# Layer 3 of an MoE, attention, MoE kernel: each expert adds its weighted rows to the output in DRAM

## The diff under test

`Yd3`, the tail and the gathers by output row go. All four shared groups and the bias matmuls (`bt`, `bi`) run in the prelude, and each output block, with all but the experts in it, is stored to `out` ("base"). For each expert, GpSimd gathers the rows of `out` that it will add to (`sums`, into `G`), VectorE's eviction computes weight times result plus `G`, and GpSimd scatters the block back to `out`. An expert's `sums` wait for all five scatters of the expert before. Padding has a row number out of bounds, and is neither read nor written. The rows' weights are stored behind the rows in `zd3`, which is now declared as float32 and 15 elements wider, and are gathered with them. The space of `R` becomes two more weight slots (six in turn), five `G` buffers and two more eviction buffers (four). The first matmul always has 512 columns; one branch covers the fourth and the fifth block.

```diff
+        deep = [l3.take([P, DC, D], BF16) for _ in range(2)]
+        G = [l3.take([P, D], F32) for _ in range(5)]
+        Ys3 = Ys + [l3.take([P, D], F32) for _ in range(2)]
+        assert l3.off <= R0 + 16 * 4 * D
...
-                if load_x:
-                    piece(j - 1)
+                piece(j - 1)
                 if j >= 1:
...
+                for n, it in enumerate(pieces):
+                    seq.append(it)
+                    if n % 2 == 0 and n // 2 < nch:
+                        seq.append(("bt", n // 2))
+                    elif n // 2 < nch:
+                        seq.append(("bi", n // 2))
+                if len(pieces) % 2 and len(pieces) // 2 < nch:
+                    seq.append(("bi", len(pieces) // 2))
+                for j in range((len(pieces) + 1) // 2, nch):
...
-                if rest:
-                    seq.append(("gt", rest[e], 0))
                 for b in range(4):
                     if e + 1 < NE:
                         seq.append(("gt", main[e + 1], b))
-                    seq.append(("m2", i, b))
+                    if rest and b == 2:
+                        seq.append(("gt", rest[e], 0))
+                    if not rest or b < 3:
+                        seq.append(("m2", i, b))
                 if rest:
-                    seq.append(("m1", rest[e]))
-                    seq.append(("m2", rest[e], 0))
+                    seq += [("m2", i, 3), ("m1", rest[e]), ("m2", rest[e], 0)]
...
+                        elif b == 3:
+                            r5 = i + 1
+                            pe.reg_load(cnt, nint[0:1, subs[i][0]:subs[i][0] + 1])
+                            pe.wait_ge(*turned(tseq[("gt", r5, 0)]))
+                            with pe.If_lt(cnt, 3 * P + 1):
+                                skipped(pe).then_inc(*m2d.up_all([(ps, i, 3, 0), (ps, i, 3, 1)]))
+                                skipped(pe).then_inc(*m1d.up_all([(ps, r5, dh) for dh in range(8)]))
+                                skipped(pe).then_inc(*m2d.up_all([(ps, r5, 0, 0), (ps, r5, 0, 1)]))
                             with pe.Else():
-                                mm2(pe, i, [b], True)
+                                mm2(pe, i, [3], True)
+                                with pe.If_lt(cnt, 4 * P + 1):
+                                    skipped(pe).then_inc(*m1d.again(8))
+                                    skipped(pe).then_inc(*m2d.again(2))
+                                with pe.Else():
+                                    mm1(pe, r5, 1, True)
+                                    mm2(pe, r5, [0], True)
...
+                            s.copy(wcs[:, b0 + b:b0 + b + 1],
+                                   xrow[home(i, b)][:, D // 2 + r:D // 2 + r + 1])
...
-                        if yb >= 2:
-                            v.wait_ge(*yst[yb % 2].at((ps, yb - 2)))
+                        if yb >= nys:
+                            done = yst if load_x else ost
+                            v.wait_ge(*done[yb % nys].at((ps, yb - nys)))
+                        if not load_x:
+                            v.wait_ge(*og[home(i, b)].at((ps, i)))
                         for n in range(2):
                             q = yseq[it + (n,)]
+                            half = slice(512 * n, 512 * n + 512)
                             v.wait_ge(*m2d.at((ps, i, b, n)))
-                            v.tensor_copy(Ys[yb % 2][:, 512 * n:512 * n + 512],
-                                          ybank[q % 3]).then_inc(*yev.up((ps, q)))
+                            if load_x:
+                                v.tensor_copy(yt[yb % nys][:, half], ybank[q % 3]).then_inc(*yev.up((ps, q)))
+                            else:
+                                k5 = subs[i][1] + b
+                                v.scalar_tensor_tensor(out=yt[yb % nys][:, half], in0=ybank[q % 3],
+                                                       scalar=wcs[:, k5:k5 + 1], in1=G[home(i, b)][:, half],
+                                                       op0=ALU.mult, op1=ALU.add).then_inc(*yev.up((ps, q)))
                     elif k == "bi":
                         j = it[1]
                         w = cn[j]
...
+                    late = [j for j in ofin if j // 4 == ng - 1]
+                    for j in ofin:
+                        if j == late[0]:
+                            load_wb(sy, (ps, 1, 1))
+                        sy.wait_ge(*yev.at((ps, yseq[("bi", j, 1)])))
+                        sy.wait_ge(*yev.at((ps, yseq[("s2", j // 4, j % 4, 1)])))
+                        sy.dma_start(out[P * j:P * (j + 1), :], R[:, j, :]).then_inc(*outs.up("base", 16))
+                    load_wb(sy, (ps, 1, 2))
+                    sy.wait_ge(*outs.at("base"))
+                    for r in range(2, NE):
+                        if r not in DIRECT:
+                            load_wb(sy, (ps, r, 1))
+                            load_wb(sy, (ps, r, 2))
+                    for i in (nsub - 2, nsub - 1):
+                        for b in range(subs[i][2]):
+                            yb = ybn[(i, b)]
+                            sy.wait_ge(*ost[yb % nys].at((ps, yb)))
+                    return
...
+                def sums(i):
+
+                    _, b0, nb = subs[i]
                     for b in range(nb):
                         h = home(i, b)
-                        before = [q for q in range(i) if subs[q][2] == nb]
-                        if before:
-                            g.wait_ge(*tdn.at((ps, tseq[("gt", before[-1], b)])))
-                        if split and (nb == 1 or b == 3):
-                            with g.If_lt(cnt, (4 * P if nb == 1 else 3 * P) + 1):
-                                g.indirect_dma_start(xg[h][0:16, :], None, zd, bass.IndirectOffsetOnAxis(
-                                    ap=idx[0:16, b0 + b:b0 + b + 1], axis=0)).then_inc(*gx[h].up((ps, i), 16))
-                            with g.Else():
-                                g.indirect_dma_start(xg[h], None, zd, bass.IndirectOffsetOnAxis(
-                                    ap=idx[:, b0 + b:b0 + b + 1], axis=0)).then_inc(*gx[h].again(16))
-                        else:
-                            g.indirect_dma_start(xg[h], None, zd, bass.IndirectOffsetOnAxis(
-                                ap=idx[:, b0 + b:b0 + b + 1], axis=0)).then_inc(*gx[h].up((ps, i), 16))
+                        g.indirect_dma_start(G[h], None, out, bass.IndirectOffsetOnAxis(
+                            ap=oidx[:, b0 + b:b0 + b + 1], axis=0), bounds_check=last_row, oob_is_err=False
+                            ).then_inc(*og[h].up((ps, i), 16))
+
+                def scatter(i, b):
+                    yb = ybn[(i, b)]
+                    b0 = subs[i][1]
+                    g.wait_ge(*yev.at((ps, yseq[("m2", i, b, 1)])))
+                    g.indirect_dma_start(out, bass.IndirectOffsetOnAxis(
+                        ap=oidx[:, b0 + b:b0 + b + 1], axis=0), yt[yb % nys], None,
+                        bounds_check=last_row, oob_is_err=False).then_inc(*ost[yb % nys].up((ps, yb), 16))
...
+                    gather(main[0], four)
+                    gather(rest[0], [0])
+                    gather(main[1], four)
+                    g.wait_ge(*odr.at(ps))
+                    g.wait_ge(*outs.at("base"))
+                    for e in range(NE):
+                        i, k = main[e], rest[e]
+                        if e:
+                            for p, b in [(main[e - 1], b) for b in four] + [(rest[e - 1], 0)]:
+                                yb = ybn[(p, b)]
+                                g.wait_ge(*ost[yb % nys].at((ps, yb)))
+                        sums(i)
+                        sums(k)
+                        if e + 2 in DIRECT:
+                            issue_w(g, (ps, e + 2, 2), eW2[e + 2])
+                        if e + 3 in DIRECT:
+                            issue_w(g, (ps, e + 3, 1), eW1[e + 3])
+                        for b in four:
+                            if e + 2 < NE:
+                                gather(main[e + 2], [b])
+                            if b == 3 and e + 1 < NE:
+                                gather(rest[e + 1], [0])
+                            scatter(i, b)
+                        scatter(k, 0)
...
-        def tail(groups, late):
-
...
-                    if it[0] == "c":
...
-                            v.scalar_tensor_tensor(out=R[:, j, :], in0=Yg[n % NG], scalar=w3[:, q, j:j + 1],
-                                                   in1=R[:, j, :], op0=ALU.mult, op1=ALU.add)
...
+        for m in (1, 2):
+            new_unit(("p3", 0, m))
+        turn = [slot[units[("p3", r, m)]] for r in ("s",) for m in (1, 2)] + [4, 5]
+        turn += [slot[units[("p3", 0, m)]] for m in (1, 2)]
+        for r in range(1, NE):
+            for m in (1, 2):
+                new_unit(("p3", r, m), turn[(2 * r + m - 3) % 6])
...
```

(107 more changed lines are left out.)

292 lines of the change are left out of this document (115 added, 177 removed).

## What the kernel has to compute

```python
def ffn(x):                       # x: rows x 1024, E = 15 experts, K = 3, H = 1024
    shared = relu(x @ sW1 + sb1) @ sW2 + sb2
    probs = softmax(x @ router_W + router_b)
    top_p, top_i = top_k(probs, 3)
    cw = zeros(n, 15); cw[row, top_i] = top_p
    h = relu(einsum('nd,edh->neh', x, eW1) + eb1)
    ye = einsum('neh,ehd->ned', h, eW2) + eb2
    return shared + einsum('ned,ne->nd', ye, cw)

x = x + 0.5 * ffn(layernorm(x))                 # layer 1
x = x + local_attention(layernorm(x))           # layer 2, window of 32 to either side
x = x + 0.5 * ffn(layernorm(x))                 # layer 3
```

## The kernel as it stood

| | |
|---|---|
| time, median of 3 (lowest, highest) | 2058.29 us (2034.68, 2084.9) |
| span of the profiled execution, slowest core | 2033.9 us |
| TensorE, VectorE, ScalarE, GpSimd busy | 81%, 34%, 37%, 22% |
| DMA, 1400 to 1900 us | 220 GB/s |
| TensorE busy, 1400 to 1500 us | 93.66 us of 100 |
| TensorE busy, 1950 to 2000 us | 37.65 us of 50 |
| tail: 128 first shared matmuls, 128 second | 30.9 us, 28.3 us |
| tail: 48 weighted adds on VectorE | 61.6 us |

### Its profile

One profiled execution on the slowest core, in us unless ns is written; L12 is line 12 of the kernel. 1 busy time (PEld: TensorE's weight loads), 2 busy tenths in 40 slices (PEclk: granted clock), 3 DMA queues, 4 the chain that ended last, 5 costly groups with the idle time before them and its releaser, 6 DMA issues. The chain is left out here.

```text
span 2033.9 us, 30226 instructions; the slowest of 8 cores (2011.0 to 2033.9 us)
## 1 busy us (share of the span) xinstructions
PE 1652.7 (81%) x10299; PEld 834.9 (41%) x10299; DVE 699.5 (34%) x1323; ACT 749.0 (37%) x1490; POOL 446.2 (22%) x427
## 2 busy tenths in 40 slices
PE   1778979997999871687999998589989979898791
PEld 0434434443444331444545553434444435444340
DVE  4283112111211125445554343472222212122267
ACT  2512322222223211356777666412433334333220
POOL 1002111111111103244543344002121111110163
PEclk9898989999999895898999997799999989999895
DMA  9997999999999989369987889974888796978598
GB/s 246 227 123 143 200 195 238 183 200 190 233 180 210 188 185 221 121 114 150 149 145 111 100 105 191 176 97 158 264 182 270 236 230 210 210 247 168 191 334 296
DMA packets 129130, 387.35 MB, mean 190 GB/s; under 512 B 11093, under 2 KB 11349, under 8 KB 124856
## 3 DMA queue, kind: packets, MB, share of 16 engines
q0 software_dynamic: 94944, 221.39, 63.7%
q1 hardware_dynamic: 31816, 154.94, 21.1%
q10 hardware_dynamic: 2192, 8.65, 1.4%
HBM read 431.80 MB, written 138.02 MB: 280 GB/s over the span
## 5 line engine op out<-in xcount | busy, mean ns | idle before, releaser
L525 PE MATMUL bk<-m,m 128*128 128x512 bf16 (+2 forms) x2112 | 431.9, 366 | 32.9 <-issue 19.9
L542 PE MATMUL bk<-m,m 128*128 128x512 bf16 x1888 | 443.8, 389 | 17.0 <-DVE m L987 13.5
L987 DVE COPY m<-bk 128x512 f32<-128x512 f32 x270 | 181.3, 689 | 458.9 <-PE bk L542 291.0
L525 PEld LDWEIGHTS bk<-m,m 128*128 128x128 bf16 x2112 | 200.5, 100 | 253.9 <-issue 59.1
L542 PEld LDWEIGHTS bk<-m,m 128*128 128x128 bf16 x1888 | 183.4, 100 | 229.9 <-issue 46.2
L678 ACT ACTIVATE m<-bk,m 128x512 bf16<-128x512 f32 (+1 forms) x264 | 173.9, 660 | 276.1 <-PE bk L525 275.3
L746 ACT COPY m<-bk 128x1024 bf16<-128x1024 bf16 x135 | 135.0, 1014 | 335.0 <-PE bk L652 335.0
L1067 POOL DMA_INDIRECT m<-zd,m x105 | 101.5, 967 | 430.0 <-PE bk L652 238.1
L996 DVE TENSOR_TENSOR m<-bk,m 128x512 f32<-128x512 f32 (+1 forms) x66 | 42.2, 686 | 379.5 <-PE bk L668 379.5
L1391 PE MATMUL bk<-m,m 128*128 128x256 bf16 (+1 forms) x1088 | 134.4, 280 | 30.5 <-ACT m L1527 14.9
L1663 POOL TENSOR_TENSOR m<-m,m 128x768 bf16<-128x768 bf16 x64 | 105.3, 1645 | 191.3 <-DVE m L1640 191.3
(11 more groups left out here) (169 smaller groups left out, 1674.5 us busy)
## 6 DMA issues: line engine op xcount, KB each, us to landing
m<-eW POOLq DMA_DIRECT2D x38, 2048.0 KB, 30.6
Yd<-m SPq DMA_DIRECT2D x135, 512.0 KB, 8.1
m<-wb SPq DMA_DIRECT2D x30, 2048.0 KB, 12.8
wb<-eW POOLq DMA_DIRECT2D x72, 512.0 KB, 10.8
m<-x ACTq DMA_DIRECT2D x4, 2048.0 KB, 23.1
zd<-m SPq DMA_DIRECT2D x32, 256.0 KB, 10.2
wb<-eW POOLq DMA_DIRECT2D x4, 2048.0 KB, 66.2
out<-m SPq DMA_DIRECT2D x16, 512.0 KB, 6.8
```

Of the source, the lines that this page charges most:

```text
L525: mm = pe.matmul(bank[2 + n % 2][:, 0:w], wt[:, c, dh * P:(dh + 1) * P], XT[:, c, 0:w] if subs[i][2] == 4 else XT5[:, c, :], start=(c == 0 ...
L542: mm = pe.matmul(ybank[q % 3], H[:, c, b * P:b * P + P], wt[:, c, 512 * n:512 * n + 512], start=(c == 0), stop=(c == DC - 1))
L987: v.tensor_copy(Ys[yb % 2][:, 512 * n:512 * n + 512], ybank[q % 3]).then_inc(*yev.up((ps, q)))
```

## On the chip

Slower: a run takes 2.1% more time than it did.

| | before | after |
|---|---|---|
| time, median of 4 | 2047.57 us | 2089.73 us |
| lowest, highest | 2034.68, 2084.9 us | 2073.32, 2101.08 us |
| ratio, after to before | | 1.0209 (95%: 1.0114 to 1.0303) |
| profiled execution, slowest core | 2033.9 us (core 1) | 2071.8 us (core 6) |
| HBM, read and written | 431.80 and 138.02 MB | 441.75 and 138.15 MB |

The change makes the kernel 2.1% slower; the interval, 1.1% to 3.0%, leaves open whether it is more or less than 2%. In some executions the cores of one die are granted a lower TensorE clock and take longer, and the ratios leave these out. Three stretches of layer 3 tell where. The prelude is counted from the first store of normalized rows to the first expert matmul; the experts' stretch from there to the start of the last one; the tail from there to the end of the core's program.

The account below looks back on a forecast made before the run. TensorE was taken to set the pace while experts run, with a tail after them. 2058 - 109 + 8 + 37 + 75 = 2069 us, lowered to 2060 as the load may partly overlap the scatters; range 1985 to 2115.

Parts of the forecast that it names:

- The weight loads ahead of the scatters: Experts 1, 5, 8, 11: scatters issued behind a weight load on the same queue; some 19 us stall each, about 75.
- How the loads cost: At experts 1, 5, 8, 11 GpSimd waits for a weight slot before any scatter: chain about 38 us, 19 hidden.
- Rival, the chain of scatter, wait and gather at every expert: Chain also shows at the other eleven experts, some 6 us each: 2135 us; no chance of its own given.
- Shared groups in the prelude: Two shared groups, 256 matmuls, 59 us, move from tail to prelude; 22 us hide in TensorE's idle time, 37 stay.
- Bias matmuls only move: Bias matmuls move without adding or removing time; no term in the sum.
- Wide first matmuls against fewer branches: Experts with few rows: wider first matmuls cost about what the removed branches give back.
- Tail: After the last expert block: some 109 us removed, about 8 us coming back as the last scatter.

## Review

### Why the time came out in the range, and which steps missed

The tail behind the experts became 107.8 us shorter, but the experts' stretch (from the first to the last expert matmul of layer 3) became 76.9 us longer and the prelude (from the first store of normalized rows to the first expert matmul) 66.1. The main cause of the loss is that the float32 weight loads of four experts stand ahead of the scatters on GpSimd's queue: without these loads the stretch fell by 68.4 us, and the kernel went from 2.1% slower than before to 1.0% faster. It had been forecast. The time (2089.73 us, where 2060 was forecast with 1985 to 2115) lies inside the range, but the range was wide, the forecast leaned to no change, and the kernel is slower. The median before had been 2058 us and is 2047.57 with one more run, so the sum of the forecast, 2069 us, would have been 2059; nearly all that it lacks is in the prelude.

**The weight loads ahead of the scatters: the cause and the size right.** Before, nothing in an expert waited for another expert's results. Now an expert's eviction needs the sums that the expert before has scattered, and both transfers go through the queue on which the weights of experts 4, 8, 11 and 14 are loaded. The forecast was 75 us. With those loads left out, and nothing in their place, the stretch fell from 583.9 to 515.5 us, and the ratio to the kernel before went from 1.0209 to 0.9902. With other weights loaded in their place by SyncE's queue the ratio was 0.9865, and the median core took 2001.3 and 2001.5 us, as long as without any load (1997.9 to 2012.5) and 50 us less than after the change. That tells against the rival that the loads cost their bandwidth wherever they are issued; the substitutes had half the bytes (bfloat16 in place of float32), so it does not exclude a small part of it. The kernel before was not run without its loads; its second matmuls waited only 2.8 us for evictions in the stretch on core 6, so the 68.4 us are set against its 76.9 as an estimate.

**How the loads cost was half right.** The forecast charged four experts (1, 5, 8, 11) with 19 us each, as GpSimd waits for a slot before it issues any scatter. The size is that, for each pair of experts in which a weight is loaded: on core 6 the four pairs (1 and 2, 5 and 6, 8 and 9, 11 and 12) take 75.4 us more than without the loads, from the gather of one expert's sums to the next one's. But the loss falls on both experts of a pair: experts 1 and 2 take 43.2 and 43.1 us, expert 3 takes 33.1, and TensorE begins experts 3 and 4 at 42.5 and 45.6 us after the expert before, where without the loads it was 29.6 and 35.4. The second expert of each pair has its load issued right behind the sums, at no wait, but its first scatter then takes 28.43 us (expert 2, core 6); the prediction did not look at this load. As the four eviction buffers come back only with their scatters, the fifth block waits too: 137.7 us of VectorE's waits on core 6 after the change, none there without the loads. The gathers of rows stand behind the loads as well: TensorE waited 22.5 us for them on core 6 (16.7 on core 5, 4.0 on core 1), and not at all without the loads. With the loads issued when their slot was free, the first of the pair fell to 24.5 us, the second rose to 57.4, and the stretch fell by 21 us: most of the loss stays with the time that the loads hold the queue, not with the slot wait.

**Rival, the chain of scatter, wait and gather at every expert: not the main cause.** Without the loads the chain is still there at all fourteen hand-overs, and the stretch is 8.5 us above the 507.0 of before. It fits for the most part behind the next expert's first matmuls: TensorE's second matmuls wait 9.0 us for evictions on core 6 and 14.0 on core 1, where it was 2.8 and 3.4 before. That holds for the median core; two cores had 548 and 563 us, and why isn't settled.

**Shared groups in the prelude: the number right, its reason not.** The forecast was 59 us of matmuls, 22 of them hidden in TensorE's idle time, 37 us left. Without those two groups the prelude took 141.8 us, against 178.1 with them: 36.3 us. But the hidden 22 us were read from a window, 1250 to 1300 us, of which 31 us lie ahead of the first store of normalized rows (1281 us), from which the prelude is counted here. TensorE's idle time in the whole prelude on core 1 went only from 29.0 us before to 24.8 after, while its busy time rose by 70.1 us: next to nothing was hidden. The 36.3 us came out because without the groups TensorE idled 38.4 us there, 13.6 more, and was granted a clock of 0.79 in place of 0.93, with the bias matmuls taking 6.5 us longer. That the number agrees with 37 is partly luck.

**"Bias matmuls only move": the step that failed.** The forecast put them at nothing in the prelude. Without the 32 bias matmuls, their additions and the transposes of their weights the prelude took 159.2 us, 18.9 less. They did leave the experts' stretch (12.7 us of TensorE's busy time there on core 6), but the stretch did not get shorter by it: with the weight loads left out it is still 8.5 us longer than before. The two prices don't add up to the prelude's growth: 66.1 - 36.3 - 18.9 = 10.9 us. Each was taken with the other in place, and they are not independent: against the 112.0 us of before, the prelude with the bias and without the two groups is 29.8 us longer, the one with the groups and without the bias 47.2. On core 1 the first expert rows were also asked for later, 105.3 us after the first store against 96.5. But the first expert matmul then followed 72.7 us behind, against 15.4 before, so that can hardly be what it waited for. How the 10.9 us divide stays open, as no run left out both.

**Wide first matmuls against fewer branches: right, as far as one execution shows.** With the narrow form put back the stretch was 587.3 us, against 583.9.

**Tail: right.** Forecast 109 us off and 8 back; measured 119.8 us from the last expert matmul before, 12.0 after, 107.8 less.

So the count is +66 us in the prelude, +77 in the experts' stretch, -108 in the tail: +35 us, where the forecast had +37, +75 and -101: +11. The prelude is 29 us over the forecast, and the tail gives 7 of them back.

### What to carry to other kernels

When a result of one step becomes an input of the next through DRAM, follow the queue that carries it, instruction by instruction: what stands ahead of the store, both in the issuing engine's program and in the transfers already queued. In the kernel before, these bulk loads stood ahead of prefetches, and the second matmuls waited 2.8 us for evictions in the whole stretch on core 6; ahead of stores that somebody waits for, one of them held a store for 28.4 us, and that wait became 58.1. Here these loads change float32 to bfloat16 on the way, for which the Trainium skill (DMA: Bandwidth & Descriptors, "SWDGE vs HWDGE vs iDMA") names GpSimd's queue as the only one; no run here tried it on another, so taking them off that queue means converting ahead, as the kernel does for the other eleven experts.

Work moved into an earlier stage should be priced there by what that stage waits for, over the whole stage, and no part put at nothing: the part that looked free (the bias) cost 18.9 us, half as much as the part that was counted. And prices taken by leaving out one part at a time need not add up; here they fell 10.9 us short.

### What the runs showed of the hardware that was not expected

The last scatters of an expert land in about 3 or about 12 us, and which it is goes with what SyncE's queue does at that time. Without the weight loads, on core 6, GpSimd's timeline has the last scatters of experts 1 and 2 and the first sums behind them:

```profile
1550.64 0.99 POOL L1194 DMA_INDIRECT out<-m,m  x1 [0.30 <-issue]
1553.70 1.04 POOL L1186 DMA_INDIRECT m<-out,m  x1 [2.07 <-DMA out<-m,m]
...
1582.35 1.01 POOL L1194 DMA_INDIRECT out<-m,m  x1 [0.30 <-issue]
1594.43 1.03 POOL L1186 DMA_INDIRECT m<-out,m  x1 [11.07 <-DMA out<-m,m]
```

That is 3.1 and 12.1 us from issue to issue. The same run's windows in two such gaps (last the granted clock, the DMA engines' busy share and GB/s), one of each kind:

```profile
1582.00:1594.00 12.00, 11.30 (x60) 5.27 (x58) 0.00 (x0) 5.23 (x9) 1.06 (x2) 1.00 0.75 277
...
1684.00:1687.00 3.00, 2.52 (x13) 0.99 (x12) 0.00 (x0) 1.44 (x4) 1.00 (x1) 1.00 0.04 0
```

SyncE's queue in the same run, 1576 to 1596 us (start, us, count):

```profile
1576.26 0.80 SPq L336 DMA_DIRECT2D m<-wb  x2
```

Two loads of stored weights, 2 MB each, are issued six us ahead of the last scatter in the long gap, and 277 GB/s flow in it. SyncE issues none from 1540 to 1556 us, around the short gap above, and none from 1670 to 1700, around the one in the windows. It is so at all fourteen hand-overs of core 6: the eight gaps of 12.1 to 14.2 us each have loads issued by SyncE in the 2 to 7 us before the last scatter, the six of 3.0 to 4.4 us have none. So a small transfer on one queue takes four times as long beside a large one on another, and the next expert's first matmuls hide it here for the most part. With substitute loads on SyncE's queue at all experts nearly all gaps were of the long kind (10 to 16 us), and yet, in the executions that the ratio counts, the median core took 2001.3 and 2001.5 us, as without the loads (1997.9 to 2012.5): the longer gaps did not show in the time. The Trainium skill (DMA: Bandwidth & Descriptors, "Anatomy of one DMA — SWDGE (gpsimd) path") gives some 2.0 us as the fixed part of such a transfer; the 3.1 us of the short gap, 1.0 us of issue included, agree with it.

The clock that TensorE is granted moved with the work that was put into the prelude. On core 1, as a share of full speed, it was 0.87 before; with the bias matmuls moved in and the shared groups left out it was 0.79, and with both moved in 0.93. A bias matmul took 602 ns on average without the groups and 378 with them, while a shared matmul stayed at 379 to 408.
